# Four chunks of layer 2 as whole fp32 products in a three-layer interaction network

**Profile.** One profiled execution on the slowest core, in us unless ns is written; L12 is line 12 of the kernel. 1 busy time (PEld: TensorE's weight loads), 2 busy tenths in 40 slices (PEclk: granted clock), 3 DMA queues, 4 the chain that ended last, 5 costly groups with the idle time before them and its releaser, 6 DMA issues.

```text
span 2779.8 us, 52071 instructions
## 1 busy us (share of the span) xinstructions
PE 2702.4 (97%) x17960; PEld 2635.3 (95%) x17960; DVE 2710.3 (97%) x2725; ACT 1737.6 (63%) x2842; POOL 0.7 (0%) x7
## 2 busy tenths in 40 slices
PE   3899999999999999999999999999999999999998
PEld 3899999999999999999999999999999999999998
DVE  5999999999999999999999999999999999999998
ACT  3566666666666666666666666666666666666664
POOL 0000000000000000000000000000000000000000
PEclk9999999999999999999999999999999999999999
DMA  9454444444445444444444444444454444445442
GB/s 215 124 143 109 112 129 116 107 124 127 110 128 144 113 108 127 122 107 119 129 124 125 130 119 107 124 126 107 113 132 117 109 128 123 107 117 130 110 108 61
DMA packets 230994, 335.70 MB, mean 121 GB/s; under 512 B 28072, under 2 KB 165268, under 8 KB 230804
## 3 DMA queue, kind: packets, MB, share of 16 engines
q1 hardware_dynamic: 230902, 334.50, 46.2%
HBM read 329.71 MB, written 6.60 MB: 121 GB/s over the span
## 4 chain that ended last, share of the span: by engine, by line
PE 66%; DVE 18%; issue 13%; DMA 1%; DVEq 1%; SPq 1%; ACT 1%; ACTq 0%
PE acc L727 45%; PE acc L728 20%; DVE z_low L403 15%; DVE s L417 1%; DVE z L398 1%; DVE z L387 1%; DMA mixed<-in_L_rec_W_dram 0%; DVEq L401 0%; DMA x_right<-x_by_unit 0%; PE turned L740 0%; DVE direct L424 0%; DVE w_split L366 0%; DMA z<-w_rows_again 0%; DVEq L402 0%; ACT w_split L618 0%
## 5 line engine op out<-in xcount | busy, mean ns | idle before, releaser
L727 PE MATMUL acc<-w_split,z_high 128*128 128x400 f32 (+1 forms) x8832 | 2667.6, 369 | 67.7 <-DVE z_low L403 53.6
L728 PE MATMUL acc<-w_split,z_low 128*128 128x200 f32 (+1 forms) x8832 | 2253.1, 255 | 0.0
L727 PEld LDWEIGHTS acc<-w_split,z_high 128*128 128x128 f32 (+1 forms) x8832 | 1662.4, 188 | 134.2 <-DVE z_low L403 75.1
L583 ACT ACTIVATE z_high<-z 128x1024 fp32r<-128x1024 f32 (+2 forms) x1152 | 1182.1, 1026 | 888.1 <-DVE z L398 700.3
L728 PEld LDWEIGHTS acc<-w_split,z_low 128*128 128x128 f32 (+1 forms) x8832 | 1692.5, 192 | 0.0
L403 DVE TENSOR_TENSOR z_low<-z,z_high 128x1024 fp32r<-128x1024 f32 (+2 forms) x1152 | 1349.1, 1171 | 2.0 <-ACT z_high L583 1.4
L398 DVE TENSOR_TENSOR z<-mixed,xb 128x1024 f32<-128x1024 f32 (+1 forms) x1024 | 1210.3, 1182 | 3.7 <-ACT mixed L608 3.6
L608 ACT ACTIVATE mixed<-turned 32x128 f32<-32x128 f32 x768 | 204.7, 267 | 8.9
L605 ACT ACTIVATE mixed<-turned 96x512 f32<-96x512 f32 x256 | 150.7, 589 | 7.9 <-PE turned L740 3.0
L387 DVE TENSOR_TENSOR z<-x_left,x_right 118x896 f32<-118x896 f32 x128 | 138.8, 1084 | 2.0 <-DMA x_right<-x_by_unit 2.0
L424 DVE SCALAR_TENSOR_TENSOR direct<-s,direct 128x400 f32<-128x400 f32 (+2 forms) x133 | 72.7, 547 | 16.5
(11 more groups left out here) (26 smaller groups left out, 38.7 us busy)
## 6 DMA issues: line engine op xcount, KB each, us to landing
xb<-x_by_unit SPq DMA_DIRECT2D x384, 384.0 KB, 4.3
x_right<-x_by_unit SPq DMA_DIRECT2D x384, 136.5 KB
xb<-x_by_unit SPq DMA_DIRECT2D x384, 128.0 KB, 4.9
xb<-x_by_unit SPq DMA_DIRECT2D x128, 336.0 KB
xb<-x_by_unit SPq DMA_DIRECT2D x128, 84.0 KB
x_left<-x_by_unit SPq DMA_DIRECT2D x384, 19.5 KB
mixed<-in_L_rec_W_dram SPq DMA_DIRECT2D x5, 600.0 KB, 8.3
x_by_unit<-mixed SPq DMA_DIRECT2D x12, 160.0 KB, 3.0
```

Of the source, the lines that this page charges most:

```text
L583: nc.scalar.activation(z_high[slot % HIGH_RING][0:rows, 0:n * T], z[0:rows, slot % RING, 0:n * T], ACT.Copy).then_inc(high, 1)
L727: nc.tensor.matmul(a[:, 0:2 * O], z_high[slot % HIGH_RING][0:rows, tok], w, start=(c == 0), stop=False, skip_group_check=True)
L728: last = nc.tensor.matmul(a[:, 0:O], z_low[slot % RING][0:rows, tok], w[:, 0:O], start=False, stop=(c == chunks - 1), skip_group_check=True)
```

**Timings so far.**

| what | value |
|---|---|
| time, median of three runs | 2781.72 us |
| the profiled execution: its time, its span | 2781.59 us, 2779.8 us |
| TensorE matmul busy (PE) | 2702.4 us, 97% |
| VectorE busy (DVE) | 2710.3 us, 97% |
| ScalarE busy (ACT) | 1737.6 us, 63% |
| 1400 to 1500 us: PE, DVE, ACT busy | 99.39, 99.47, 63.04 us |
| granted TensorE clock there, as a share of full | 1.00 |
| share of 16 DMA engines there | 0.50 |

**Task.**

```python
B, F0, D = 512, 39, 32
hidden = x                                   # [B, 39, 32]
for i in range(3):                           # LAYER_SIZE = [200, 200, 200]
    z = jnp.einsum('bmd,bnd->bmnd', x, hidden).reshape(B, -1, D)
    cur = jnp.einsum('bcd,co->bod', z, Ws[i]) + bs[i][None, :, None]
    cur = jax.nn.relu(cur)
    if i != 2:
        hidden, direct = cur[:, :100, :], cur[:, 100:, :]
    else:
        direct = cur
    finals.append(direct)
return jnp.sum(jnp.concatenate(finals, axis=1), axis=-1)   # [B, 400]
```

**Patch.** The first four chunks of layer 2 are no longer split. Their product z stays fp32 and is multiplied by the unsplit fp32 weight of 200 columns in one matmul each. z_high and z_low of that group cover its last four chunks only. A buffer z_whole for the four products lies directly in front of the ring, so that where the group's slot is slot 0 one VectorE instruction writes both; in another slot there are two. The direct sums of VectorE move behind product0, and one z_low of the start-up moves forward.

```diff
+WHOLE = 4
+def split_from(layer, g):
+    return WHOLE if (layer, g) == (2, 0) else 0
+def split_chunks(layer, g):
+    return group_chunks(g) - split_from(layer, g)
...
-                   2: sb("w_split2", [P, CHUNKS, 2 * O], F32R)}
+                   2: sb("w_split2", [P, CHUNKS - WHOLE, 2 * O], F32R)}
+        w_whole = sb("w_whole", [P, WHOLE, O])
...
-        z = sb("z", [P, RING, GROUP * T])
+        z_both = sb("z", [P, WHOLE * T + RING * GROUP * T])
+        z_whole = z_both[:, 0:WHOLE * T]
+        z = z_both[:, WHOLE * T:].rearrange("p (r e) -> p r e", r=RING)
...
+                if split_from(layer, g):
+                    if not (isinstance(u, int) and u == 0):
+                        dve.wait_ge(whole_used, u)
+                    dst = z_both[:, 0:n * T].rearrange("p (c t) -> p c t", t=T)
+                    if slot % RING:
+                        nc.vector.tensor_tensor(dst[:, 0:WHOLE, :], left[:, 0:WHOLE, :], xb[par][:, 0:WHOLE, :], ALU.mult)
+                        n, c0 = n - WHOLE, WHOLE
+                        dst = z[:, slot % RING, 0:n * T].rearrange("p (c t) -> p c t", t=T)
+                        left = left[:, WHOLE:, :]
+                nc.vector.tensor_tensor(dst, left, xb[par][:, c0:c0 + n, :], ALU.mult).then_inc(product, 1)
...
-                directs(r, d, n)
                 q = 4
                 if a == 0:
                     product0(n + 2, base + 4, slot(4))
+                directs(r, d, n)
+                if a == 0:
                     lows(base + 3, slot(3), P, group_chunks(3))
...
-                lows(base + q, slot(q), P, group_chunks(0))
+                lows(base + q, slot(q), P, split_chunks(2, 0))
...
-                highs(base + q, slot(q), P, group_chunks(0))
+                highs(base + q, slot(q), P, split_chunks(2, 0))
...
+                if split_from(layer, g):
+                    pe.wait_ge(product, number + 1)
+                    for c in range(WHOLE):
+                        used = nc.tensor.matmul(a[:, 0:O], z_whole[:, c * T:(c + 1) * T], w_whole[:, c, :], start=(c == 0), stop=False,
+                                                skip_group_check=True)
+                    used.then_inc(whole_used, 1)
                 pe.wait_ge(low, number + 1)
```

More of the change, by code:

```diff
@@ L155, in cin_kernel @@
         w_low_done = sem("w_low_done")
+        w_whole_in = sem("w_whole_in")
+        whole_used = sem("whole_used")
         product = sem("product")
@@ L174, in stage @@
             home = xb[1][:, :, :].rearrange("p c t -> p (c t)") if (l, g // 2) == (1, 1) else mixed
-            at, n = ((g + l - 1) % 2 if home is mixed else g % 2) * GROUP * O, group_chunks(g)
+            at, n = ((g + l - 1) % 2 if home is mixed else g % 2) * GROUP * O, split_chunks(l, g)
             return home[:, at:at + n * O].rearrange("p (c o) -> p c o", o=O)
-        z_all = z[:, :, :].rearrange("p r e -> p (r e)")
+        z_all = z_both
         pair_w, pair_w2 = (z_all[:, i * L0_CHUNKS * O:(i + 1) * L0_CHUNKS * O].rearrange("p (c o) -> p c o", o=O) for i in range(2))
@@ L189, in piece @@
         def piece(l, g):
-            return w_split[l][:, GROUP * g:GROUP * g + group_chunks(g), :]
+            at = GROUP * g + split_from(l, g) - (WHOLE if l == 2 else 0)
+            return w_split[l][:, at:at + split_chunks(l, g), :]
         def load_w(queue, l, g, w, bias):
             k = GROUPS * (l - 1) + g
-            a, n = GROUP * g, group_chunks(g)
+            skip, n = split_from(l, g), split_chunks(l, g)
+            a = GROUP * g + skip
             wt, row = w.tensor, HID * O
             st = stage(l, g)
+            if skip:
+                queue.dma_start(w_whole[0:MAIN, :, :], bass.AP(wt, 0, [[O, MAIN], [row, skip], [1, O]])).then_inc(w_whole_in, 16)
+                queue.dma_start(w_whole[MAIN:P, :, :], bass.AP(wt, CHUNKS * row, [[O, P - MAIN], [row, skip], [1, O]])).then_inc(w_whole_in, 16)
             queue.dma_start(st[0:MAIN, :, :], bass.AP(wt, a * row, [[O, MAIN], [row, n], [1, O]])).then_inc(w_in[k], 16)
@@ L199, in load_w @@
                 queue.dma_start(st[MAIN:P, :, :],
-                                bass.AP(wt, CHUNKS * row + 32 * g * O, [[O, P - MAIN], [row, n], [1, O]])).then_inc(w_in[k], 16)
+                                bass.AP(wt, (CHUNKS + skip) * row + 32 * g * O, [[O, P - MAIN], [row, n], [1, O]])).then_inc(w_in[k], 16)
             else:
@@ L394, in product12 @@
                     dve.wait_ge(xb_in[g], XB_COUNT[g] * (u + 1))
-                n = group_chunks(g)
+                n, c0 = group_chunks(g), GROUP * g
+                dst = z[:, slot % RING, 0:n * T].rearrange("p (c t) -> p c t", t=T)
                 left = hid[layer][:, par, g, :].unsqueeze(1).to_broadcast([P, n, T])
-                dst = z[:, slot % RING, 0:n * T].rearrange("p (c t) -> p c t", t=T)
-                nc.vector.tensor_tensor(dst, left, xb[par][:, GROUP * g:GROUP * g + n, :], ALU.mult).then_inc(product, 1)
+                if split_from(layer, g):
[5 more added lines that the diff above has]
+                        n, c0 = n - WHOLE, WHOLE
+                        dst = z[:, slot % RING, 0:n * T].rearrange("p (c t) -> p c t", t=T)
+                        left = left[:, WHOLE:, :]
+                nc.vector.tensor_tensor(dst, left, xb[par][:, c0:c0 + n, :], ALU.mult).then_inc(product, 1)
             def lows(number, slot, rows, n):
@@ L493, in _ @@
             lows(at + 3, at + 3, P, group_chunks(3))
+            lows(at + GROUPS, at + GROUPS, L0_ROWS, L0_CHUNKS)
             low_piece(5, 2, 0)
@@ L508, in period @@
                 product12(1, n, par, 0, base, slot(0))
-                if second:
-                    lows(base - 1, slot(-1), L0_ROWS, L0_CHUNKS)
-                else:
+                if not second:
                     lows(base - 1, slot(-1), P, group_chunks(3))
@@ L565, in _ @@
                 product12(2, UNITS - 1, 1, g, at + g, at + g)
-                lows(at + g - 1, at + g - 1, P, group_chunks(g - 1))
+                lows(at + g - 1, at + g - 1, P, split_chunks(2, g - 1))
             lows(at + 3, at + 3, P, group_chunks(3))
@@ L712, in _ @@
             for g in range(GROUPS):
-                highs(at + g, at + g, P, group_chunks(g))
+                highs(at + g, at + g, P, split_chunks(2, g))
             second_half2(at + 3)
@@ L719, in multiply @@
             def multiply(layer, number, slot, g=0):
-                c0, n = (0, L0_CHUNKS) if layer == 0 else (GROUP * g, group_chunks(g))
+                c0, n = (0, L0_CHUNKS) if layer == 0 else (GROUP * g + split_from(layer, g), split_chunks(layer, g))
                 rows, chunks = (L0_ROWS, L0_CHUNKS) if layer == 0 else (P, CHUNKS)
                 a = acc[:, layer, :]
+                if split_from(layer, g):
[4 more added lines that the diff above has]
+                    used.then_inc(whole_used, 1)
                 pe.wait_ge(low, number + 1)
@@ L725, in multiply @@
                     tok = slice((c - c0) * T, (c - c0 + 1) * T)
-                    w = w_split[layer][0:rows, c, :]
+                    w = w_split[layer][0:rows, c - (WHOLE if layer == 2 else 0), :]
                     nc.tensor.matmul(a[:, 0:2 * O], z_high[slot % HIGH_RING][0:rows, tok], w, start=(c == 0), stop=False, skip_group_check=True)
@@ L793, in period @@
                         pe.wait_ge(w_low_done, 2 + GROUPS + g)
+                        if g == 0:
+                            pe.wait_ge(w_whole_in, 32)
                     if final and g == GROUPS - 1:
```

**Effect.** The kernel now needs 2.2% less time.

The changed kernel takes 2720.91 us (median of four runs, 2719.24 to 2722.41) against 2781.70 us before (2778.2 to 2781.84): ratio 0.9783, 95% interval 0.9771 to 0.9796, 61 us or 2.2% faster.

A forecast was written before the change was run, and what follows sets the result against it. VectorE was taken to bound the kernel before at 21.11 us a unit, TensorE after at 20.73 + 0.24 = 20.97 us. That is 0.14 us less, 18 us over 126 units: 2764 us, range 2745 to 2800.

The forecast's parts named there:

- hole in front of the direct sums: VectorE gap after the L417 sum, to be closed by moving the direct sums behind product0: about 0.15 us.
- VectorE bounded the kernel before and TensorE would after: Steady units: VectorE bounds at 21.11 us before, TensorE at 20.97 us after, 0.14 us less a unit.
- VectorE would need 20.4 us a unit: VectorE's steady need after losing half a z_low, about 0.53 us, and a hole of about 0.15 us.
- only real slack: TensorE's wait for the unit's one late z_low, 0.67 us against 0.29: 0.38 us a unit.
- its own demand is 20.73 us a unit: TensorE's need for a steady unit before the change: the unit's 21.11 us without the 0.38 us wait.
- The price of a whole fp32 product: TensorE: 0.35 us for each whole product against 0.29 us a pair, 0.24 us more for four.
- The count of four products of 200 columns: TensorE: one whole fp32 product estimated as four such products, 800 columns against a pair's 600; 0.39 us by columns alone.
- from 0.39 to 0.35 us: TensorE's whole product: price lowered because one weight load must be hidden instead of the pair's two.
- The rival forecast: TensorE's whole products: exposed weight loads or mode stalls, 0.43 us each, 21.29 us a unit, 2804 us; slower overall 0.24.
- 126 equal units: Whole kernel: the gain of 0.14 us a unit counted over 126 units, 18 us.
- the 67 us: VectorE: what its saving alone would give, far more than the 18 us forecast.

**Why the prediction was wrong.**

**What caused the measured time.** Before the change VectorE bounded each unit at 21.10 us, and TensorE needed 20.48 us for it: that is what the unit took once VectorE was relieved and TensorE left as it was (the kernel then ran in 2704.3 us). The change takes 0.74 us a unit off VectorE, 0.53 us for half a z_low and 0.21 us for a hole in front of the direct sums, and puts four fp32 products on TensorE, which lengthen its own need from 20.48 to 20.66 us. TensorE is now the bound, its weight loads without a hole: 20.66 us a unit, 0.44 us less, 53.8 us over 122 units; start-up and tail give the other 5.4 us of the spans' 59.2. That the saving on VectorE is the cause in these units, and not anything that the whole products do, is shown by the changed kernel with the full-width z_low put back: 2746.8 us, with a unit of 20.88 us, that of the kernel before with only the direct sums moved (2753.6 us; the 6.7 us between the two lie in start-up and tail, and what makes them was not found).

**That VectorE bounded the kernel before and TensorE would after: right.** Moving the direct sums alone, which touches VectorE only, gave 2753.6 us for 2780.4. In the changed kernel the same move is worth nothing: with the sums put back it took 2721.2 us against 2720.9. That VectorE would need 20.4 us a unit came out too: it needs 20.88 us with the sums moved, and 20.88 - 0.53 = 20.35.

**The step that failed: TensorE's "only real slack" is 0.38 us, "its own demand is 20.73 us a unit".** The demand is 20.48 us and the slack was 0.63 us. I had seen one hole, where the trace names VectorE's z_low as the releaser. There was a second one in each unit, of 0.2 to 0.3 us, at the start of layer 2's first group. In the stretch that I read the trace names it "issue", that is, it puts it down to nothing that the profile shows, and I counted it as TensorE's own work. These are the two lines of the waits view of the kernel before, 1400 to 1500 us, which is 4.7 units (columns: total us, times, longest):

```profile
PEld acc L727 <- DVE z_low L403: 1.6, 5, 0.4
PEld acc L727 <- issue: 1.4, 5, 0.3
```

Together 3.0 us in 100, 0.63 us a unit: the measured slack. The name "issue" is not even the rule. The same view from 500 to 600 us gives all nine waits of that stretch, both holes of each unit, to z_low:

```profile
PEld acc L727 <- DVE z_low L403: 2.6, 9, 0.4
```

and over the 122 units it has 210 waits on z_low, 59.5 us, and 22 "issue", 6.0 us. These are 0.54 us a unit; the weight loads' whole idle time there is 2574.67 - 2499.75 = 74.9 us, 0.61 us a unit, so about 0.08 us a unit lies in gaps too short for the waits view. The timeline of the kernel before at the second hole shows what it waited for:

```profile
1403.51 1.22 DVE L403 TENSOR_TENSOR z_low<-z,z_high 128x1024 fp32r<-128x1024 f32 x1
...
1404.56 0.25 PE L728 MATMUL acc<-w_split,z_low 118*128 118x200 f32 x1
...
1404.84 0.19 PEld L727 LDWEIGHTS acc<-w_split,z_high 128*128 128x128 f32 x1 [0.28 <-issue]
```

The z_low of that group ends at 1403.51 + 1.22 = 1404.73, and the load starts 0.11 us behind it. At the same place 41 units earlier the load starts 0.05 us behind its z_low (538.16 + 1.22 = 539.38 us), and the trace names z_low:

```profile
538.16 1.22 DVE L403 TENSOR_TENSOR z_low<-z,z_high 128x1024 fp32r<-128x1024 f32 x1
...
539.43 0.19 PEld L727 LDWEIGHTS acc<-w_split,z_high 128*128 128x128 f32 x1 [0.22 <-DVE z_low L403]
```

In the kernel with VectorE relieved the weight loads have no hole at all, so the "issue" was a wait. With the demand right, the rest of the sum gives 20.48 + 0.24 = 20.72 us a unit, 0.39 us less, 2781.7 - 126 x 0.39 = 2733 us, 12 us above the measured time and no longer 43. Of these 12 us about 7 come of the price of the whole products, below, and most of the rest of the start-up and the tail.

**The price of a whole fp32 product: near, in part by luck.** I took 0.35 us for a whole product of 200 columns against 0.29 us for the pair of split matmuls (400 and 200 columns) that it replaces, 0.24 us a unit for four. The trace shows 0.34 us, and the two TensorE-bound kernels, with and without whole products, differ by 20.66 - 20.48 = 0.18 us a unit, 0.046 us for each product. The count of four products of 200 columns, 800 in all, fits: 1.65 - 0.29 = 1.36 us for four are 0.34 us each, 816 clocks at the full 2.4 GHz, which the granted clock of 1.00 shows. The Trainium skill, FP8 and Floating Point Precision, section TensorE Precision Notes, counts four passes for true fp32; the trace agrees, with 816 clocks for 200 columns, about four to a column. But I came from 0.39 to 0.35 us by reckoning one weight load where the pair has two, and the trace has two weight loads for each fp32 product as well: that reason was wrong, and only its result was near. The rival forecast, 0.43 us a product with exposed weight loads or changes of mode and so 2804 us, did not come: 0.34 us was measured, and no hole.

**What is left out by the sum:** the start-up and the tail, 5.4 us of the gain, to which I gave nothing beyond 126 equal units. The hole in front of the direct sums was 0.21 us where I took 0.15; behind TensorE's bound that had no effect. And the 67 us that VectorE's saving was said to give by itself counts half a z_low only, 126 x 0.53; with the moved sums, from 21.11 to 20.4 us a unit, the prediction's own terms give 86 to 89 us. No term of the forecast hangs on it.

**What to carry to other kernels.**

When two engines are both near 100%, the gain from relieving the first is set by the slack of the second, so measure that slack whole: on TensorE by the idle share of its weight loads, every hole of them, also those put down to "issue". Such a hole is likely a wait when it closes just behind the end of another engine's instruction, here 0.05 to 0.11 us; a second stretch of the same trace, or a run with that engine relieved, tells. Dearer work on TensorE can be cheaper than the VectorE work that avoids it: here 0.18 us a unit on TensorE took 0.53 us off VectorE.

**What the runs showed of the hardware that was not expected.**

- Here the matmuls' busy share hid TensorE's slack and the weight loads' told it. In the three kernels bounded by VectorE the matmuls were busy 99.4 to 100% while the unit was 0.63, 0.40 and 0.22 us longer than TensorE needed; the weight loads were idle 3.0%, 2.0% and 1.1% of four stretches of 100 us (from 500, 1400, 2000 and 2500 us), which of a unit of 21.10, 20.88 and 20.88 us is 0.64, 0.41 and 0.22 us. The sums of the stretches, in this order: the kernel before, the kernel before with only the direct sums moved, the changed kernel with the full-width z_low put back:

```profile
sum 400.00, PE 397.90 PEld 387.90 DVE 397.53 ACT 253.03 POOL 0.00; mean PE 99.48 PEld 96.97 DVE 99.38 ACT 63.26 POOL 0.00
```

```profile
sum 400.00, PE 399.56 PEld 392.19 DVE 400.00 ACT 260.44 POOL 0.00; mean PE 99.89 PEld 98.05 DVE 100.00 ACT 65.11 POOL 0.00
```

```profile
sum 400.00, PE 400.00 PEld 395.70 DVE 400.00 ACT 251.04 POOL 0.00; mean PE 100.00 PEld 98.92 DVE 100.00 ACT 62.76 POOL 0.00
```

- In the kernel before with only the direct sums moved (2753.6 us) the chain of waits gives TensorE 96% of the span, as in the changed kernel, though VectorE bounds it (its page, part 4, below). The chain did not tell which of two nearly equal engines was the bound.

```profile
PE 96%; DMA 1%; DVE 1%; SPq 1%; ACT 0%; issue 0%; DVEq 0%; ACTq 0%
```

- One fp32 matmul of 128x128 by 200 columns is recorded as two weight loads and two matmuls, 0.34 us in all, and the changes from fp32r to fp32 and back showed no hole: the weight loads of the changed kernel are busy 100% of the four stretches of 100 us.
